# Up of both halves as seven block products, with three products of down and worg accumulated in PSUM

## The chip, the cores and the metric

One core of one Trainium2 chip runs the kernel. The metric is the device time of one execution in microseconds; beside it the profiled execution has a span (first to last instruction) and a granted clock of TensorE. Below, TensorE is PE, VectorE is DVE, ScalarE is ACT, GpSimd is POOL, and SP issues most DMAs.

## The reference, cut to what matters

Two residual layers on x (8 batches, 128 tokens each, 512 features). Batches 0 to 3 are half 0, batches 4 to 7 are half 1; each half has 512 tokens.

```python
x = x + ffn0(einsum('bsi,boi->bso', x, w0[adapter_ids]))       # dense 512x512, block scales, bias
c = einsum('bsi,oi->bso', x, w1) + bias + lora                 # second layer, first matrix
base = einsum('bsi,oi->bso', c, W_org)
coeffs = softmax((c.mean(axis=1) @ Wq.T) @ keys.T / sqrt(128)) # 8 experts for each batch
h = einsum('bsi,eir->bser', c, lora_down)                      # 8 x 64 = 512 columns
delta = einsum('be,bser,ero->bso', coeffs, h, lora_up)
x = x + base + delta
```

## The kernel before

Everything is fp32. A product of two fp32 matrices is made of three matmuls on parts: each operand is rounded (part `hi`, ACT) and the rest is taken (part `lo`, DVE, function `low`), and `three_passes` (L980, L981, L982) runs hi\*hi, hi\*lo, lo\*hi into one PSUM bank. A bank holds 128 x 512 fp32; there are eight.

Each engine's program is written out by hand; engines meet at semaphores. Up to 91 us the program is untouched by the change but for the waits of four copies. From there on it runs:

- **Down and worg** of both halves together are a product of two-by-two blocks (token halves, feature halves), done as seven block products P1 to P7 (in place of eight) of four output tiles m = 0 to 3 each, on the banks `LOWER` and `UPPER`; a tile is 6 matmuls, a product 24. PE's order is P1, P2, P6, P5, P3, P7, P4. DVE adds products from PSUM to tiles in SBUF: `make_d0` (d0 = P1 + P2: the h of half 0), `make_v` (v = P1 + P6), `make_w` (w = v + P5), `make_d1` (d1 = w + P3: the h of half 1), all at L783. ACT copies P1 and P7 out (`copy_p1` L526, `copy_p7` L531).
- **The coefficients** are small steps beside P2 and P6: `query`, `scores`, softmax, `spread` on PE, with DVE and ACT between.
- **split_h** scales h by coefficients (one per batch and expert, 128 x 128 pieces) into hi (ACT, L545) and lo (DVE, L843).
- **Up** (`stage_u`) is dense: for each half four output tiles of 12 matmuls, the last tile of half 1 in two halves of 256 tokens. Half 0 accumulates on the banks that hold P4.
- **The adds.** POOL issues DMAs that add the residual x1 (L384) and then P7 (L389) to the tiles `total[h][m]` in SBUF; `added[h][m]` counts both. DVE's last step for a tile (`add_total`, L853) waits for both adds and adds the PSUM bank; SP then stores the tile (L352).

Of the kernel before, what the change touches and what calls it, by code (L numbers as in the profile page):

```python
# [40 lines left out]
P = 128  # L41


def adaln_ffn_program(nc, xT, adapter_ids, labels, w0, wd, wd_scale, bias0, w1, bias1,
# [54 lines left out]
    def bank_user_before(g):  # L99
# [29 lines left out]
    out_tiles = [[(m, UPPER[m], 0, HB) for m in range(KT)],  # L129
                 [(m, LOWER[m], 0, HB) for m in range(KT - 1)]  # L130
                 + [(KT - 1, LOWER[-1], 0, HB // 2), (KT - 1, UPPER[0], HB // 2, HB)]]
    tiles_before = [0, KT]

    with ExitStack() as ctx:
# [52 lines left out]
        h_of = [y_pair, c_pair]  # L187
# [38 lines left out]
        p1_sb = in_slots(up0, up1)  # L226
        v_sb, d0_sb, w_sb = p1_sb, in_slots(s1, s2), in_slots(a22, a12)
        d1_sb, p7_sb = [c_raw[1][:, m, :] for m in range(KT)], in_slots(a21, a11)
        total = [v_sb, w_sb]

# [20 lines left out]
        out_stored = [sem(f"out_stored{i}") for i in range(sum(map(len, out_tiles)))]  # L251
# [18 lines left out]
        d0_ready, v_ready, w_ready, d1_ready = sem("d0_ready"), sem("v_ready"), sem("w_ready"), sem("d1_ready")  # L270
        added = [[sem(f"added{h}_{m}") for m in range(KT)] for h in range(HALVES)]
        h_hi, h_lo = sem("h_hi"), sem("h_lo")
# [38 lines left out]
        def _(sp):  # L311
# [37 lines left out]
            for h in range(HALVES):  # L349
                for n, (m, _, b0, b1) in enumerate(out_tiles[h], tiles_before[h]):  # L350
                    sp.wait_ge(out_ready, n + 1)
                    sp.dma_start(out[h, m, :, b0:b1, :], by_batch(total[h][m])[:, b0:b1, :]).then_inc(out_stored[n], 16)  # L352
# [5 lines left out]
        def _(pool):  # L358
# [34 lines left out]
        def _(act):  # L393
# [127 lines left out]

            def copy_p1(m):

                act.wait_ge(product_done, products_to["P1"] + m + 1)
                act.wait_ge(up_lo, CHUNKS)
# [737 lines left out]
```

## Time and profile before

| | |
|---|---|
| Time, median of 3 runs (lowest to highest) | 152.08 us (151.93 to 155.84) |
| Time of the profiled execution | 152.18 us |
| Its span | 150.5 us |
| PE, DVE, ACT, POOL busy share | 97%, 68%, 48%, 17% |

The time lies 1.68 us above the span in the profiled execution. A matmul's row lasts longer than the step to the next one, since they are pipelined: the cost of one in a stream is the distance of two starts. Where an engine's rows stand without a gap, it waited for nothing.

### The profile page before, as it was taken

To read this page: it belongs to the slowest core of one execution; us is meant where nothing else is said; L and a number is where in the kernel's file an instruction comes from. 1 tells how busy PE (TensorE), PEld (TensorE's weight loads), DVE (VectorE), ACT (ScalarE), POOL (GpSimd) and SP (SyncE) were. 2 spreads that over 40 slices of the span, in tenths; PEclk is the share of its full clock that TensorE was granted. 3 is DMA by queue.
4 is the path that set the end of the run, shared out by engine and by line. 5 is a ranking of instruction groups with operands and counts; after the bars stand their busy time and mean duration, and the time that the engine had idled before them with its cause. 6 is when DMAs were issued, how large, how long until landed. Compare 5 with 4: busy or idle time off the path is not lost.

```text
span 150.5 us, 2174 instructions
## 1 busy us (share of the span) xinstructions
PE 145.3 (97%) x752; PEld 121.2 (81%) x752; DVE 102.1 (68%) x174; ACT 72.4 (48%) x133; POOL 26.1 (17%) x40
## 2 busy tenths in 40 slices
PE   5999999999999999999999999999999999999992
PEld 2299999889898888788897888778888888888892
DVE  1001699779997992799999777659999991013251
ACT  2001469596888953846377953373385940000000
POOL 2000002262150000000000000000049956800000
PEclk9999999999999999999999999999999999999999
DMA  3899999999988200000000000000009999999763
GB/s 73 263 316 417 410 407 403 395 392 364 357 323 258 101 4 0 0 0 0 0 0 0 4 0 0 0 0 0 4 0 122 134 134 143 174 183 224 201 246 121
DMA packets 12508, 23.24 MB, mean 154 GB/s; under 512 B 1616, under 2 KB 5968, under 8 KB 12496
## 3 DMA queue, kind: packets, MB, share of 16 engines
q1 hardware_dynamic: 6048, 17.57, 31.5%
q0 software_dynamic: 5872, 5.25, 23.5%
q10 hardware_dynamic: 576, 0.27, 0.9%
q8 instruction: 6, 0.10, 0.3%
q14 instruction: 6, 0.05, 0.1%
HBM read 16.79 MB, written 2.10 MB: 126 GB/s over the span
## 4 chain that ended last, share of the span: by engine, by line
PE 87%; DMA 6%; SPq 4%; issue 1%; DVE 0%; DVEq 0%
PE bank L980 27%; PE bank L981 26%; PE bank L982 26%; DMA staged<-w 6%; PE bank L1087 3%; SPq L328 2%; PE bank L1028 1%; PE bank L1012 1%; PE bank L1101 1%; SPq L333 1%; PE bank L1159 1%; SPq L323 0%; PE bank L1172 0%; SPq L341 0%; DVE staged L853 0%
## 5 line engine op out<-in xcount | busy, mean ns | idle before, releaser
L384 POOL DMA_DIRECT2D staged<-x x8 | 10.5, 2975 | 66.0 <-DVE staged L783 66.0
L980 PE MATMUL bank<-y_hi,wd_hi 128*128 128x256 f32 (+1 forms) x64 | 21.9, 341 | 0.0
L982 PE MATMUL bank<-y_hi,wd_lo 128*128 128x256 f32 (+1 forms) x64 | 21.5, 336 | 0.0
L981 PE MATMUL bank<-y_lo,wd_hi 128*128 128x256 f32 (+1 forms) x64 | 21.5, 336 | 0.0
L853 DVE TENSOR_TENSOR staged<-bank,staged 128x512 f32<-128x512 f32 (+1 forms) x9 | 5.5, 630 | 18.1 <-DMA staged<-staged 15.3
L644 DVE TENSOR_TENSOR y_lo<-bank,y_hi 128x512 fp32r<-128x512 f32 x8 | 5.5, 687 | 17.3 <-ACT y_hi L438 17.3
L980 PEld LDWEIGHTS bank<-y_hi,wd_hi 128*128 128x128 f32 x64 | 12.1, 189 | 1.9 <-DVE y_lo L644 0.7
L1012 PEld LDWEIGHTS bank<-x,staged 128*128 128x128 f32 x96 | 10.9, 192 | 2.8 <-issue 2.8
L982 PEld LDWEIGHTS bank<-y_hi,wd_lo 128*128 128x128 f32 x64 | 12.1, 189 | 1.3
L981 PEld LDWEIGHTS bank<-y_lo,wd_hi 128*128 128x128 f32 x64 | 12.1, 190 | 1.2
L980 PE MATMUL bank<-x1s_hi,w_hi 128*128 128x512 f32 x32 | 12.6, 393 | 0.0
L981 PE MATMUL bank<-x1s_lo,w_hi 128*128 128x512 f32 x32 | 12.5, 390 | 0.0
L982 PE MATMUL bank<-x1s_hi,w_lo 128*128 128x512 f32 x32 | 12.5, 389 | 0.0
L1012 PE MATMUL bank<-x,staged 128*128 128x128 f32 x96 | 11.4, 277 | 0.9 <-DMA staged<-w 0.9
L389 POOL DMA_DIRECT2D staged<-staged x8 | 10.9, 1476 | 3.3 <-DMA staged<-x 2.9
L438 ACT ACTIVATE y_hi<-bank 128x512 fp32r<-128x512 f32 x8 | 4.7, 589 | 12.7 <-PE bank L1012 10.8
L371 POOL DMA_DIRECT2D lora_a_sb<-lora_a x8 | 4.5, 566 | 35.7 <-issue 35.7
L644 DVE TENSOR_TENSOR worg_lo<-staged,worg_hi 128x1024 fp32r<-128x1024 f32 x8 | 9.6, 1222 | 0.9 <-ACT worg_hi L413 0.9
L446 ACT ACTIVATE x1s_hi<-x 128x512 fp32r<-128x512 f32 x8 | 5.0, 630 | 7.6 <-DVE x L690 7.6
L644 DVE TENSOR_TENSOR down_lo<-staged,down_hi 128x1024 fp32r<-128x1024 f32 x7 | 8.4, 1219 | 0.0
L484 ACT ACTIVATE c_raw<-bank,bias_sb 128x512 f32<-128x512 f32 x8 | 5.5, 687 | 4.5 <-PE bank L1101 4.5
L783 DVE TENSOR_TENSOR staged<-bank,staged 128x512 f32<-128x512 f32 x12 | 7.6, 679 | 0.0
(134 smaller groups left out, 354.0 us busy)
## 6 DMA issues: line engine op xcount, KB each, us to landing
staged<-w SPq DMA_DIRECT2D x18, 512.0 KB, 9.7
staged<-x POOLq DMA_DIRECT2D x8, 256.0 KB, 9.5
staged<-staged POOLq DMA_DIRECT2D x8, 256.0 KB, 10.8
x<-xT SPq DMA_DIRECT2D x7, 256.0 KB, 8.2
out<-staged SPq DMA_DIRECT2D x7, 256.0 KB, 2.2
staged<-wd SPq DMA_DIRECT2D x2, 512.0 KB, 9.8
staged<-worg SPq DMA_DIRECT2D x2, 512.0 KB, 9.1
staged<-down SPq DMA_DIRECT2D x2, 512.0 KB, 9.0
```

What stands on the lines that cost most here:

```text
L384: pool.dma_start(by_batch(total[h][m]), half_x1(h, m), accum_op=ALU.add).then_inc(added[h][m], 16)
L389: pool.dma_start(total[h][m], p7_sb[m], accum_op=ALU.add).then_inc(added[h][m], 16)
L438: nc.scalar.activation(y_pair[0][:, :, at:at + S], turned_in(b)[:, :].rearrange("p (k s) -> p k s", k=KT), ACT.Copy)\
L446: nc.scalar.activation(by_batch(x1_pair[0][:, m, :]), half_x1(h, m), ACT.Copy).then_inc(f_hi, 1)
L484: nc.scalar.activation(c_raw[h][:, m, :], bank[group_bank[g]][:, :], ACT.Identity, bias=bias1_sb[:, m:m + 1]).then_inc(c_raw_ready, 1)
L644: return nc.vector.tensor_tensor(out_lo, value, f32(hi), ALU.subtract)
L783: nc.vector.tensor_tensor(out, bank[product_banks[product][m]][:, :], value, ALU.add).then_inc(ready, 1)
L853: nc.vector.tensor_tensor(total[h][m][:, cols], bank[at][:, cols], total[h][m][:, cols], ALU.add)\
L980: nc.tensor.matmul(acc, s_hi, m_hi, start=first, stop=False)
L981: nc.tensor.matmul(acc, s_hi, m_lo, start=False, stop=False)
L982: return nc.tensor.matmul(acc, s_lo, m_hi, start=False, stop=last)
L1012: last = nc.tensor.matmul(bank[b][:, m * P:(m + 1) * P], staged[n % STAGES][:, at:at + P], x1[:, b, k, :], start=False, stop=k == KT - 1 a ...
```

## The change

- **Up** becomes seven block products too (`UP_PRODUCTS`, function `stage_up`): two output tiles each, two k-steps, three passes, so 12 matmuls of 512 tokens for a product; the second tile of the last product runs as two halves of 256 tokens. Its weights need four sums of blocks (`combine_up` on DVE, `round_up_sums` on ACT, `low_up_sums` on DVE), its activations four differences of scaled h (`subtract_up` on DVE), and h is scaled first (`scale_h`, ACT, both halves) and rounded after (`round_up_acts` on ACT, `low_up_acts` on DVE).
- **P6, P5 and P3** accumulate in PSUM on P1's banks `LOWER` (`ON_TOP`); v and w are copied out by ACT (`copy_v`, `copy_w`) and d1 is read out of the bank by `scale_h(1, t)`. P2, P7 and P4 use `UPPER`. `make_v`, `make_w`, `make_d1` go. P7's tiles wait for d0, and P4's tiles wait for `copy_p7`, since P4 now follows P7 on the same banks.
- **The end**: DVE adds banks to the tiles in nine sums (`sum_up`) and nine last adds (`finish`), both behind `added[h][m]`; PE's up products P6, P5 and P3 wait for some of these. POOL's eight adds of x1 follow v and w in place of w and d1, and its eight adds of P7 come one tile at a time.
- **query** moves behind P2's last tile, `scores` and `spread` behind P6's tiles 0 and 2, and `make_d0` moves up in DVE's list.

The diff, cut to its core:

```diff
-    LOWER, UPPER = [0, 1, 2, 4], [5, 6, 7, MISC]
+    LOWER, UPPER = [0, 1, 2, 4], [MISC, 5, 6, 7]
     PRODUCTS = ["P1", "P2", "P6", "P5", "P3", "P7", "P4"]
-    product_banks = {"P1": LOWER, "P2": LOWER, "P6": UPPER, "P5": LOWER, "P3": UPPER, "P7": LOWER, "P4": UPPER}
+    product_banks = {"P1": LOWER, "P2": UPPER, "P6": LOWER, "P5": LOWER, "P3": LOWER, "P7": UPPER, "P4": UPPER}
+
+    ON_TOP = ("P6", "P5", "P3")
...
+    UP_PRODUCTS = ["P1", "P2", "P6", "P7", "P4", "P5", "P3"]
+    up_products_to = {p: CK * n for n, p in enumerate(UP_PRODUCTS)}
+    up_banks = {"P1": LOWER[:CK], "P6": LOWER[:CK], "P5": LOWER[:CK], "P3": LOWER[:CK], "P7": LOWER[CK:],
+                "P2": UPPER[:CK], "P4": UPPER[CK:]}
...
+        p1_sb = v_sb = in_slots(s1, s2)
+        d0_sb, w_sb, p7_sb = in_slots(a21, a11), in_slots(a22, a12), in_slots(up0, up1)
...
+        h11, h21 = by_k(a21[:, :]), by_k(a11[:, :])
+        h12, h22 = c_raw[1][:, 0:CK, :], c_raw[1][:, CK:KT, :]
+        up_t1, up_t2, up_t3, up_t4 = c_raw[0][:, 0:CK, :], h11, h12, h21
+        up_values = {"P1": h11, "P2": h21, "P6": up_t2, "P7": up_t3, "P4": up_t4, "P5": up_t1, "P3": h22}
+        up_acts_of = {"P1": half_of(c_pair, 1), "P2": half_of(y_pair, 0), "P6": half_of(y_pair, 1),
...
-            for h, tile_ready in enumerate((w_ready, d1_ready)):
+            for h, tile_ready in enumerate((v_ready, w_ready)):
...
-            for m in range(KT):
+            for h, m in ((0, 0), (0, 1), (0, 2), (0, 3), (1, 2), (1, 3), (1, 0), (1, 1)):
                 pool.wait_ge(p7_copied, m + 1)
-                for h in range(HALVES):
-                    pool.wait_ge(added[h][m], 16)
-                    pool.dma_start(total[h][m], p7_sb[m], accum_op=ALU.add).then_inc(added[h][m], 16)
+                pool.wait_ge(added[h][m], 16)
+                pool.dma_start(total[h][m], p7_sb[m], accum_op=ALU.add).then_inc(added[h][m], 16)
...
+            def copy_product(ready, out, product, m):
+
+                act.wait_ge(product_done, products_to[product] + m + 1)
+                nc.scalar.activation(out[m], bank[product_banks[product][m]][:, :], ACT.Copy).then_inc(ready, 1)
...
+            def copy_v(m):
+
+                act.wait_ge(d0_ready, m + 1)
+                copy_product(v_ready, v_sb, "P6", m)
+
+            def copy_w(m):
+
+                act.wait_ge(product_lo, len(WEIGHTS))
+                copy_product(w_ready, w_sb, "P5", m)
...
             def copy_p7(m):
 
-                act.wait_ge(product_done, products_to["P7"] + m + 1)
-                nc.scalar.activation(p7_sb[m], bank[LOWER[m]][:, :], ACT.Copy).then_inc(p7_copied, 1)
+                act.wait_ge(up_sums_lo, CHUNKS)
+                copy_product(p7_copied, p7_sb, "P7", m)
...
+            def scale_h(h, t):
 
                 act.wait_ge(coeffs_ready, 1)
-                act.wait_ge(d1_ready if h else d0_ready, t + 1)
-                act.wait_ge(product_done, products_to["P3" if h else "P6" if t < CK else "P5"] + KT)
+                if h:
+                    act.wait_ge(product_done, products_to["P3"] + t + 1)
+                    act.wait_ge(acts_lo, acts_at["P3", CK - 1])
+                else:
+                    act.wait_ge(d0_ready, t + 1)
+                src, out = (bank[LOWER[t]], c_raw[1][:, t, :]) if h else (d0_sb[t], d0_sb[t])
                 for b in range(HB):
                     cols = slice(S * b, S * (b + 1))
-                    last = nc.scalar.activation(h_of[h][0][:, t, cols], (d1_sb if h else d0_sb)[t][:, cols], ACT.Copy,
+                    last = nc.scalar.activation(out[:, cols], src[:, cols], ACT.Copy,
                                                 scale=coeffs[:, t, HB * h + b:HB * h + b + 1])
-                last.then_inc(h_hi, 1)
+                last.then_inc(h_scaled, 1)
+
...
+            def round_up_acts(product):
+
+                if product in UP_T_SUMS:
+                    act.wait_ge(up_t_summed, UP_T_SUMS[product])
+                else:
+                    act.wait_ge(h_scaled, {"P1": CK, "P2": KT, "P3": 2 * KT}[product])
+                taken_from = {"P1": "P2", "P2": "P6", "P6": "P5", "P3": "P3", "P7": "P7", "P4": "P4", "P5": "P4"}[product]
+                act.wait_ge(product_done, products_to[taken_from] + KT)
+                nc.scalar.activation(up_acts_of[product][0], up_values[product], ACT.Copy).then_inc(up_acts_hi, 1)
...
+            copy_v(0)
             round_acts("P7", 1)
+            copy_v(1)
             round_acts("P3", 0)
+            copy_v(2)
             round_acts("P3", 1)
-            split_h(0, 0)
-            split_h(0, 1)
-            round_acts("P4", 0)
-            round_acts("P4", 1)
-            split_h(0, 2)
-            split_h(0, 3)
+            copy_v(3)
+            scale_h(0, 0)
+            copy_w(0)
+            round_up_sums(0)
+            copy_w(1)
+            round_up_sums(1)
+            copy_w(2)
+            scale_h(0, 1)
+            copy_w(3)
+            round_up_acts("P1")
+            scale_h(0, 2)
+            scale_h(0, 3)
+            round_up_acts("P2")
+            for k in range(CK):
+                round_acts("P4", k)
+            for t in range(KT):
+                scale_h(1, t)
             for m in range(KT):
-                split_h(1, m)
                 copy_p7(m)
+            for product in UP_PRODUCTS[2:]:
...
+            def sum_up(product, h, m):
+
+                at, cols = {"P1": m, "P6": m - CK, "P7": m, "P5": m}[product], slice(0, TOK)
+                dve.wait_ge(up_done, up_products_to[product] + m % CK + 1)
+                dve.wait_ge(added[h][m], 32)
+                if product == "P7" and h == 0:
+                    dve.wait_ge(up_summed, up_sum_at["P6", 0, m])
...
+                nc.vector.tensor_tensor(total[h][m][:, cols], bank[LOWER[at]][:, cols], total[h][m][:, cols], ALU.add)\
+                    .then_inc(up_summed, 1)
+
+            def finish(n):
+
+                h, m, b0, b1 = OUT_TILES[n]
+                product = {(0, 0): "P2", (0, 1): "P4", (1, 1): "P5", (1, 0): "P3"}[h, m // CK]
...
+                dve.wait_ge(up_done, up_products_to[product] + m % CK + (2 if b0 else 1))
+                dve.wait_ge(added[h][m], 32)
+                sums = {"P2": ("P1", 0, m), "P4": ("P7", 0, m), "P5": ("P7", 1, m), "P3": ("P5", 1, 1)}[product]
+                if product != "P3" or b0:
+                    dve.wait_ge(up_summed, up_sum_at[sums])
+                cols = slice(S * b0, S * b1)
+                nc.vector.tensor_tensor(total[h][m][:, cols], at[:, cols], total[h][m][:, cols], ALU.add)\
+                    .then_inc(out_ready, 1)
...
-            for m in range(KT):
-                make_v(m)
+            for name in ("S2", "S4"):
+                combine_up(name)
+            low_up_sums(0)
             subtract_tile("T4", 0)
             subtract_tile("T4", 1)
-            for m in range(KT):
-                make_w(m)
+            low_up_sums(1)
+            low_up_acts("P1")
             low_acts("P4", 0)
             low_acts("P4", 1)
-            for m in range(KT):
-                make_d1(m)
-            for h in range(HALVES):
-                for t in range(KT):
-                    split_h(h, t)
-            for h in range(HALVES):
-                add_total(h)
+            low_up_acts("P2")
+            for product in ("P5", "P6", "P7", "P4"):
+                subtract_up(product)
+            low_up_acts("P6")
+            low_up_acts("P7")
+            for m in range(CK):
+                sum_up("P1", 0, m)
+            low_up_acts("P4")
+            for m in range(CK):
+                finish(m)
+            low_up_acts("P5")
+            low_up_acts("P3")
+            for m in range(CK, KT):
+                sum_up("P6", 0, m)
+            for m in range(CK, KT):
+                for h in range(HALVES):
+                    sum_up("P7", h, m)
+            for n in range(CK, KT + 1):
+                finish(n)
+            sum_up("P5", 1, 1)
+            for n in range(KT + 1, len(OUT_TILES)):
+                finish(n)
...
-                    pe.wait_ge({"P2": p1_copied, "P5": d0_ready, "P3": v_ready, "P7": w_ready, "P4": d1_ready}[product],
+                    pe.wait_ge({"P6": p1_copied, "P5": v_ready, "P3": w_ready, "P7": d0_ready, "P4": p7_copied}[product],
                                m + 1)
...
-                                            acts_tile(acts_of[product], k), k == 0, closes and k == CK - 1)
+                                            acts_tile(acts_of[product], k), k == 0 and product not in ON_TOP,
+                                            closes and k == CK - 1, product in ON_TOP)
...
+            def free_up_bank(product, m):
+
+                if product == "P1":
+                    pe.wait_ge(h_scaled, KT + m + 1)
+                elif product == "P7":
+                    pe.wait_ge(h_scaled, KT + CK + m + 1)
+                elif product == "P6":
+                    pe.wait_ge(up_summed, up_sum_at["P1", 0, m])
+                elif product == "P5":
+                    pe.wait_ge(up_summed, up_sum_at["P6", 0, CK + m])
+                elif product == "P3":
+                    pe.wait_ge(out_ready, KT + m + 1)
...
+                pe.wait_ge(up_acts_lo, UP_ACTS[product])
+                pair_of, first_col = up_weights_of[product]
+                pieces = [(m, bank[up_banks[product][m]], 0, TOK) for m in range(CK)]
+                if product == "P3":
+                    pieces[1:] = [(1, bank[LOWER[1]], 0, TOK // 2), (1, bank[LOWER[CK]], TOK // 2, TOK)]
+                for n, (m, acc, c0, c1) in enumerate(pieces):
...
+                    starts = product in ("P1", "P7") or n == CK
+                    on_top = product in ON_TOP and n < CK
+                    for k in range(CK):
+                        at = slice(first_col + m * P, first_col + (m + 1) * P)
+                        last = three_passes(acc[:, c0:c1], parts(pair_of, slice(None), k, at),
+                                            parts(up_acts_of[product], slice(None), k, slice(c0, c1)),
+                                            starts and k == 0, k == CK - 1, on_top)
                     last.then_inc(up_done, 1)
...
-            stage_p("P2", after={2: query, 3: scores})
-            stage_p("P6", after={1: spread})
+            stage_p("P2", after={3: query})
+            stage_p("P6", after={0: scores, 2: spread})
             stage_p("P5")
             stage_p("P3")
             stage_p("P7")
             stage_p("P4", closes=False)
-            stage_u(0)
-            stage_u(1)
+            for product in UP_PRODUCTS:
+                stage_up(product)
```

ACT up to the first copy of P7, before (L497 is `round_acts`, L545 `split_h`, L531 the copy of P7; the names are the tiles with their buffer numbers).

```order
L497 ACTIVATE c_hi<-c_raw1 128x512 [waits product_done,c_raw_ready] x2
L545 ACTIVATE y_hi<-staged2,coeffs 128x128 [waits product_done,d0_ready,coeffs_ready]
...
L497 ACTIVATE x1s_hi<-c_raw0 128x512 [waits group_done,t_summed] x2
L545 ACTIVATE y_hi<-staged3,coeffs 128x128 [waits product_done,d0_ready,coeffs_ready]
...
L545 ACTIVATE c_hi<-c_raw1,coeffs 128x128 [waits product_done,d1_ready,coeffs_ready]
L545 ACTIVATE c_hi<-c_raw1,coeffs 128x128 x3
L531 ACTIVATE staged4<-bank0 128x512 [waits product_done]
```

ACT at the same place now, from the wait for the sum S2 to the first copy of P7 (L583 `round_up_sums`, L602 `scale_h`, L614 `round_up_acts`, L525 `round_acts`, L553 copies out of PSUM).

```order
L583 ACTIVATE down_hi<-staged0 128x1024 [waits product_done,up_s_summed]
L553 ACTIVATE staged5<-bank1 128x512 [waits product_done,product_lo]
L583 ACTIVATE w1_hi<-staged1 128x1024 [waits group_done,up_s_summed]
...
L614 ACTIVATE y_hi<-staged6 128x1024 [waits product_done,h_scaled]
L525 ACTIVATE x1s_hi<-c_raw0 128x512 [waits group_done,t_summed] x2
L602 ACTIVATE c_raw1<-bank0,coeffs 128x128 [waits acts_lo,product_done,coeffs_ready]
...
L602 ACTIVATE c_raw1<-bank4,coeffs 128x128 [waits acts_lo,product_done,coeffs_ready]
L602 ACTIVATE c_raw1<-bank4,coeffs 128x128 x3
L553 ACTIVATE staged0<-bank3 128x512 [waits product_done,up_sums_lo]
```

The first copy of P7 stood after one scaled tile of half 1; now it stands after all four, after two sums and after the copies and roundings ahead of them.

PE at P4's first tile, before:

```order
L981 MATMUL bank4<-x1s_lo,down_hi 128x512
L982 MATMUL bank4<-x1s_hi,down_lo 128x512
L980 MATMUL bank5<-x1s_hi,x_parts 128x512 [waits acts_lo,d1_ready,product_lo]
L981 MATMUL bank5<-x1s_lo,x_parts 128x512
L982 MATMUL bank5<-x1s_hi,x_parts 128x512
```

and now (L1106 to L1108 are the three passes):

```order
L1107 MATMUL bank7<-x1s_lo,down_hi 128x512
L1108 MATMUL bank7<-x1s_hi,down_lo 128x512
L1106 MATMUL bank3<-x1s_hi,x_parts 128x512 [waits acts_lo,p7_copied,product_lo]
L1107 MATMUL bank3<-x1s_lo,x_parts 128x512
L1108 MATMUL bank3<-x1s_hi,x_parts 128x512
```

The wait for d1 (DVE) has become a wait for ACT's copy of P7.

DVE behind its last subtraction of up, now (L726 `low_up_acts`, L945 `sum_up`, L961 `finish`):

```order
L726 TENSOR_TENSOR y_lo<-staged4,y_hi 128x1024 [waits up_acts_hi]
L726 TENSOR_TENSOR x1s_lo<-c_raw1,x1s_hi 128x1024 [waits up_acts_hi]
L945 TENSOR_TENSOR staged2<-bank0,staged2 128x512 [waits added0_0,up_done]
L945 TENSOR_TENSOR staged2<-bank1,staged2 128x512 [waits added0_1,up_done]
L726 TENSOR_TENSOR x1s_lo<-staged6,x1s_hi 128x1024 [waits up_acts_hi]
L961 TENSOR_TENSOR staged2<-bank3,staged2 128x512 [waits up_summed,added0_0,up_done]
L961 TENSOR_TENSOR staged2<-bank5,staged2 128x512 [waits up_summed,added0_1,up_done]
```

Before, nothing but the nine adds of `add_total` stood behind the wait for `added`; now operands of PE's later products (here up's P4, P5 and P3) do.

## Rows read from the trace of the kernel before

**Rows 1.** The page: engines' busy time, granted clock in 40 slices, the chain.

```profile
PE 145.3 (97%) x752; PEld 121.2 (81%) x752; DVE 102.1 (68%) x174; ACT 72.4 (48%) x133; POOL 26.1 (17%) x40
PEclk9999999999999999999999999999999999999999
PE 87%; DMA 6%; SPq 4%; issue 1%; DVE 0%; DVEq 0%
```

**Rows 2.** Timeline, PE (start us, us, instruction): first matmuls of P2, P5, P4, up, last tile.

```profile
91.02 0.39 PE L980 MATMUL bank<-c_hi,down_hi 128*128 128x512 f32 x1
...
103.95 0.39 PE L980 MATMUL bank<-y_hi,worg_hi 128*128 128x512 f32 x1
...
120.27 0.39 PE L980 MATMUL bank<-x1s_hi,x_parts 128*128 128x512 f32 x1
...
125.71 0.39 PE L980 MATMUL bank<-y_hi,wd_hi 128*128 128x512 f32 x1
...
144.75 0.28 PE L980 MATMUL bank<-c_hi,wd_hi 128*128 128x256 f32 x1
```

**Rows 3.** The chain's last pieces: start, us, what.

```profile
147.66 0.13 PE bank L982
...
147.89 0.42 DVE staged L853
```

**Rows 4.** Timeline, DVE (start us, us, instruction, idle before it and releaser).

```profile
86.91 0.69 DVE L745 TENSOR_TENSOR c_raw<-c_raw 128x512 f32<-128x512 f32 x1
87.70 0.69 DVE L745 TENSOR_TENSOR y_tok<-c_raw 128x512 f32<-128x512 f32 x1
...
97.70 0.15 DVE L818 TENSOR_REDUCE score_max<-bank 8x1 f32<-8x8 f32 x1 [0.84 <-PE bank L1165]
...
99.07 0.67 DVE L783 TENSOR_TENSOR staged<-bank,staged 128x512 f32<-128x512 f32 x1
...
101.91 1.22 DVE L644 TENSOR_TENSOR w_lo<-staged,w_hi 128x1024 fp32r<-128x1024 f32 x1
103.04 1.28 DVE L783 TENSOR_TENSOR staged<-bank,staged 128x512 f32<-128x512 f32 x2
104.24 1.28 DVE L644 TENSOR_TENSOR x1s_lo<-c_raw,x1s_hi 128x512 fp32r<-128x512 f32 x2
```

**Rows 5.** Timeline, ACT.

```profile
98.33 1.04 ACT L512 ACTIVATE w_hi<-staged 128x1024 fp32r<-128x1024 f32 x1
99.28 0.61 ACT L497 ACTIVATE x1s_hi<-c_raw 128x512 fp32r<-128x512 f32 x1
99.80 1.13 ACT L497 ACTIVATE c_hi<-c_raw 128x512 fp32r<-128x512 f32 x2
...
116.88 1.27 ACT L545 ACTIVATE c_hi<-c_raw,coeffs 128x128 fp32r<-128x128 f32 x4
118.06 0.58 ACT L531 ACTIVATE staged<-bank 128x512 f32<-128x512 f32 x1
118.53 1.27 ACT L545 ACTIVATE c_hi<-c_raw,coeffs 128x128 fp32r<-128x128 f32 x4
```

**Rows 6.** POOL's adds of x1 (L384) and of P7 (L389), by line.

```profile
L384 POOL DMA_DIRECT2D staged<-x x8: 1348/2966/4635, 111.2 to 117.1; - x8
DMA to landing us min/median/max: 4.5/9.5/13.7
...
L389 POOL DMA_DIRECT2D staged<-staged x8: 856/1022/4795, 117.8 to 131.1; - x8
DMA to landing us min/median/max: 8.7/10.8/14.6
```

**Rows 7.** DVE's waits for adds; DMA rate by stretch (last column GB/s).

```profile
DVE staged L853 <- DMA staged<-staged: 15.3, 4, 7.7
...
116.00:120.00 4.00, 4.00 (x19) 3.34 (x18) 4.00 (x16) 4.00 (x13) 4.00 (x6) 1.00 1.26 133
...
136.00:140.00 4.00, 4.00 (x20) 3.30 (x19) 0.82 (x2) 0.00 (x0) 0.00 (x0) 1.00 1.10 228
```

More of the change, by code:

```diff
@@ L250, in adaln_ffn_program @@
         lora_b_in = [sem(f"lora_b_in{i}") for i in range(HB)]
-        out_stored = [sem(f"out_stored{i}") for i in range(sum(map(len, out_tiles)))]
+        out_stored = [sem(f"out_stored{i}") for i in range(len(OUT_TILES))]
         zeros_ready = sem("zeros_ready")
@@ L778, in low_up @@
                 low(lo, by_k(staged[n % STAGES][:, :]), hi).then_inc(up_lo, 1)
-            def plus_bank(out, product, m, value, ready):
-                dve.wait_ge(product_done, products_to[product] + m + 1)
-                nc.vector.tensor_tensor(out, bank[product_banks[product][m]][:, :], value, ALU.add).then_inc(ready, 1)
             def make_d0(m):
@@ new lines, in combine_up @@
+            def combine_up(name):
+                out, a, b, op = {"S1": (up_a22, up_a21, up_a22, ALU.add), "S3": (up_a21, up_a11, up_a21, ALU.subtract),
+                                 "S2": (up_a11, up_a22, up_a11, ALU.subtract),
+                                 "S4": (up_a12, up_a12, up_a11, ALU.subtract)}[name]
+                if name == "S1":
+                    dve.wait_ge(up_lo, CHUNKS)
+                else:
+                    dve.wait_ge(up_s_summed, UP_S_SUMS[name] - 1)
+                nc.vector.tensor_tensor(out, a, b, op).then_inc(up_s_summed, 1)
@@ new lines, in low_up_sums, with subtract_up @@
+            def low_up_sums(c):
+                dve.wait_ge(up_sums_hi, c + 1)
+                hi, lo = (up_s2_s3, up_s4_s1)[c]
+                low(lo, by_k((up0, up1)[c][:, :]), hi).then_inc(up_sums_lo, 1)
+            def subtract_up(product):
+                out, a, b = {"P5": (up_t1, h12, h11), "P6": (up_t2, h22, up_t1), "P7": (up_t3, h22, h12),
+                             "P4": (up_t4, h21, up_t2)}[product]
+                if product == "P5":
+                    dve.wait_ge(h_scaled, KT + CK)
+                    dve.wait_ge(acts_lo, acts_at["P5", CK - 1])
+                elif product == "P6":
+                    dve.wait_ge(h_scaled, 2 * KT)
+                    dve.wait_ge(up_acts_lo, UP_ACTS["P1"])
+                elif product == "P4":
+                    dve.wait_ge(up_acts_lo, UP_ACTS["P2"])
+                if product != "P5":
+                    dve.wait_ge(up_t_summed, UP_T_SUMS[product] - 1)
+                nc.vector.tensor_tensor(out, a, b, ALU.subtract).then_inc(up_t_summed, 1)
@@ L812, in copy_q, with low_up_acts @@
+            def low_up_acts(product):
+                dve.wait_ge(up_acts_hi, UP_ACTS[product])
+                hi, lo = up_acts_of[product]
+                low(lo, up_values[product], hi).then_inc(up_acts_lo, 1)
             def copy_q():
@@ L975, in _, with three_passes @@
+            low_up_acts("P5")
[10 more added lines that the diff above has]
+                finish(n)
         @block.tensor
         def _(pe):
-            def three_passes(acc, stationary, moving, first=False, last=False):
+            def three_passes(acc, stationary, moving, first=False, last=False, on_top=False):
@@ L979, in three_passes @@
                 (s_hi, s_lo), (m_hi, m_lo) = stationary, moving
-                nc.tensor.matmul(acc, s_hi, m_hi, start=first, stop=False)
-                nc.tensor.matmul(acc, s_hi, m_lo, start=False, stop=False)
-                return nc.tensor.matmul(acc, s_lo, m_hi, start=False, stop=last)
+                nc.tensor.matmul(acc, s_hi, m_hi, start=first, stop=False, skip_group_check=on_top)
+                nc.tensor.matmul(acc, s_hi, m_lo, start=False, stop=False, skip_group_check=on_top)
@@ L984, in parts @@
+                return nc.tensor.matmul(acc, s_lo, m_hi, start=False, stop=last, skip_group_check=on_top)
             def parts(two, *at):
@@ L1135, in stage_p @@
                         after[m]()
[L1137 to L1150 removed]
+            def free_up_bank(product, m):
[3 more added lines that the diff above has]
+                    pe.wait_ge(h_scaled, KT + CK + m + 1)
+                elif product == "P6":
+                    pe.wait_ge(up_summed, up_sum_at["P1", 0, m])
[3 more added lines that the diff above has]
+                    pe.wait_ge(out_ready, KT + m + 1)
```

144 lines of the change are left out of this document (72 added, 72 removed).

## The prediction

> **What bounds the kernel now.** I read the page first. PE is busy for 97% of the span, it makes 87% of the chain that ended last, and its granted clock is at full speed in all 40 slices [rows 1], which is the level of 2.4 GHz. So the time is the sum of PE's steps, plus a short tail. The timeline of PE gives the price of one step: from P5's first matmul (103.95) to the first of up (125.71) there are four products of 24 matmuls, 21.76 us for 96, so 0.2267 us for one of 512 tokens, and P4's start at 120.27 lies on that grid (72 steps), so there is no gap [rows 2]. The last tile (24 matmuls of 256 tokens) begins at 144.75 [rows 2] and PE's last piece ends at 147.79 on the chain, with DVE's last add at 147.89 [rows 3]: about 0.12 us each. DVE and ACT are not the bound: 68% and 48% [rows 1]. But each has dense stretches, and what matters for the change is whether one of them now comes later than PE.
>
> The sum is made against the profiled execution, 152.18 us (span 150.5, 1.68 around it); the median of the runs shown is 152.08, so the two can be read as one. A difference of 2% is 3.0 us, about what a measurement of this kernel can tell from no change.
>
> **What is removed from PE.** Up before is eight output tiles of 12 matmuls, the last in two halves: 84 of 512 tokens and 24 of 256. Up now is seven products of 12, the last tile in halves: 78 of 512 and 12 of 256. That removes 6 x 0.2267 + 12 x 0.12 = 2.80 us of steps on the path. Accumulating P6, P5 and P3 on P1's banks removes no matmul; it removes 12 additions of 0.60 us on DVE, which was not the bound. So the most that the change can give is 2.80 us, 1.8%.
>
> **What moves at the front, at nothing.** Query, scores and spread still stand once each between P2's start and P5's start, each at a tile's end, so the stretch 91.02 to 103.95 [rows 2] should stay as long. Their cover: query now waits for d0's first tile, which DVE makes at 94.8 to 95.5 (its list is the old one up to there), and P2 ends at 91.02 + 24 x 0.2267 = 96.46, so there is 1 us to spare. Scores come one tile (1.36 us) later than before, and the spread needs the softmax's diagonal: DVE takes its maximum at 97.70 + 1.36 = 99.06 [rows 4], and the diagonal ends near 101.1, while PE reaches the spread at 101.8. If that cover of 0.7 us is gone, PE loses just the excess.
>
> **The wait that is added: P4 behind ACT's copy of P7.** Before, P4's first tile waited for d1 and PE never stood there (120.27 is on the grid). Now it waits for `copy_p7(0)`, and this copy stands at the end of a long list on ACT. I walk it.
>
> DVE first, since ACT waits for the sum S2. Before, 1.37 us passed from the maximum of the scores to the next addition of a product (97.70 to 99.07). Now the maximum is at 99.06 and one addition of d0 (0.60) stands in that stretch, so DVE begins P3's `low_weights` at 101.03. A 128x1024 subtraction costs 1.13 us (101.91 to 103.04), a 128x512 one 0.60 (103.04 to 104.24), and one that needs its predecessor's result 0.79 (86.91 to 87.70) [rows 4]. So S2 begins at 101.03 + 1.13 + 3 x 0.60 + 0.11 (coefficients) + 0.79 + 0.60 + 0.60 = 106.06 and ends 0.69 later, 106.75. ACT's copies before it are through by 106.4, so ACT waits for S2 and starts its rounding at 106.8.
>
> From there ACT has, up to the copy: rounding of 128x1024, 0.95 each (98.33 to 99.28), copies from PSUM 0.47 (118.06 to 118.53), four scaled pieces from SBUF 1.18 (116.88 to 118.06), roundings of 128x512 0.52 (99.28 to 99.80) [rows 5]. The list is two sums of weights (1.90), three copies of w (1.41), three scaled tiles of half 0 (3.54), two roundings for up (1.90), two for P4 (1.04): 106.8 + 9.79 = 116.6. Then come the four scaled tiles of half 1, which read PSUM. No row shows such pieces. The upper bound is the SBUF price, 4 x 1.18 = 4.72; the lower bound takes off what a PSUM source saves on a 128x512 copy (0.52 against 0.47, 0.05 for each of 16 instructions, 0.8): 3.92. The copy itself lasts 0.58 [rows 5]. It ends at 121.1 or 121.9, and PE can go on at 121.2 or 122.0, while it comes to P4 at 120.27. **A stall of 0.9 to 1.7 us.** I take 0.9, as the row of the same source is the nearer one.
>
> P4's other three tiles are not late: a copy costs 0.47 and a tile 1.36. What queues behind the copies on ACT are the roundings for up's later products, below.
>
> **Up's own waits, costed at nothing, with their cover.** With P4 at 121.2, up begins at 126.7 and its seven products begin 2.72 us apart: P1, P2, P6 (132.2), P7 (134.9), P4 (137.6), P5 (140.3), P3 (143.1). DVE's four differences wait for the scaled half 1 (120.5) and take 0.79 + 0.53 each, so they end near 125; the low parts of P6 and P7 follow by 127.5, five us early. P4's rounding on ACT needs x1's buffer, free when the down product P4 ends (126.9), so its low part comes at about 131, P5's near 134, P3's near 135; each has 6 us or more. P5 on top of bank 0 needs `sum_up` of P6 at 136, 4 us early. The tight one is the end: P3's second tile (due 144.4) waits for the add of P5's second tile, which PE ends at 143.1; with 0.27 to DVE's start, 0.36 and 0.69 of DVE, that is 144.4 also. I put 0.1 on it, and 0.1 on the four last stores, which now leave within 2.1 us: **0.2** together (none to 0.5).
>
> All of DVE's sums stand behind `added`. The adds of x1 now follow v and w, from 101 to 112 us, and move 2.1 MB at about 133 GB/s [rows 7], so they have landed by 119. The adds of P7 begin at 121.2 on an empty queue: 4.5 us to landing (the lowest of x1's) [rows 6], then 1.15 to 1.97 us for each further 256 KB (at 228 or 133 GB/s [rows 7]). The first lands at 125.7, the second by 127.7, the eighth by 139.5; DVE asks for them at 128.4, 129.7 and 143.3.
>
> **The sum.** 152.18 - 2.80 + 0.9 + 0.2 = **150.5 us**.
>
> **The rivals.**
>
> *No stall at P4.* If DVE's list or ACT's pieces are quicker than their rows by 0.9 us in sum, the copy is in time: 152.18 - 2.80 + 0.2 = 149.6. For it speaks that half 1's pieces have no row; against it that ACT's list is counted from rows and leaves 0.9 us to be found.
>
> *The adds of P7 land late, and DVE holds PE.* In the trace before they took 8.7 to 14.6 us, median 10.8 [rows 6], and DVE stood 15.3 us for them [rows 7], which cost PE nothing there. Now PE's up products wait for DVE's sums. With 10.8 us the first add lands at 132.0: P6's first tile (due 132.2) starts at 132.8, the second loses 0.2, and DVE, 10 us of listed work from the add that P5's second tile waits on, frees P3's second tile near 145.4 in place of 144.4. That is 1.2 us more, 151.8. Beyond it each us of delay is a us of time: 14.6 gives 155.6, slower than before. It decides from 11.2 us between issue and landing. For it speaks the median; against it that those adds queued behind x1's, issued 111.2 to 117.1 [rows 6] and landing until 128, while now the queue is empty 2 us before. A row of POOL bears on it too: one issue of P7's adds lasted 4.8 us beside a busy DVE, the median 1.0 [rows 6], but x1's eight issues began 0.84 us apart beside the same DVE, so I leave issues at 1.0. The Trainium skill (SBUF — State Buffer, Who interferes with whom) states that a VectorE instruction with two SBUF inputs contends with a GpSimd instruction that reads SBUF, and DVE's differences and low parts have two such inputs just when these adds are issued. By that, were the first two issues held 4.8 us each, the second add would land near 134 and the time be 151.8 as in this rival; by the starts of x1's issues it stays 150.5.
>
> *PE's clock falls in the stall.* No row shows a pause of this length in mid-run, and the clock never left the upper level. At 1.2 GHz P4's 24 matmuls would cost 5.4 us more: 156.0.
>
> **How the numbers follow.** Forecast with a stall of 0.9 to 1.7: 0.60 (150.2 to 151.4). No stall: 0.14 (149.3 to 149.9). Late adds: 0.16, of it 0.05 beyond 155. Clock: 0.03. Other waits unseen here: 0.07. The range 149.4 to 152.3 leaves out the long end of the late adds, the clock and some of the rest. Faster by over 2% (under 149.0) has nearly no case, as 2.80 us is all there is: 0.04. Slower by over 2% (over 155.1): 0.08. Within 2%: 0.88.
>
> **What would show it.** In the profile after: P5's start at about 104; one gap on PE of about a us before the first matmul of P4, released by ACT; up in 78 and 12 matmuls from there with no gap; POOL's eight second adds landing in 4 to 8 us. Wrong would be: a gap at spread, at up's P6 or P5 released by DVE, DVE waiting for adds behind 128 us, a granted clock below full, or no gap at P4.

## The result and the profile after

The kernel after takes 150.39 us (median of four runs, 150.38 to 150.46), the kernel before 152.14 us (four runs, 151.93 to 155.84). The ratio is 0.9891, with a 95% interval of 0.9871 to 0.991: 1% faster. The forecast was 150.5 us, in a range of 149.4 to 152.3. The time came out near the forecast, but three things inside the sum did not: the stall was larger, the end was free, and the start was earlier. (Now and then an execution of any of these kernels meets a lower granted clock by itself and takes longer; the ratios leave out those that lie far off, such as the 155.84.)

The profiled execution takes 150.40 us, with a span of 148.7 us. The page of the kernel after answers to [rows 1]:

```profile
PE 142.8 (96%) x734; PEld 118.6 (80%) x734; DVE 110.0 (74%) x156; ACT 84.3 (57%) x150; POOL 26.1 (18%) x40
...
PE 86%; DMA 6%; SPq 4%; issue 2%; DVE 0%
```

PE is still the bound, with 18 matmuls fewer. DVE and ACT both do more than before. DVE loses 12 additions, but up's sums, differences and low parts cost it more than that.

The timeline of PE shows the places of [rows 2]: P2, P5, the end of P7, P4, up, and the last tile.

```profile
90.75 0.39 PE L1106 MATMUL bank<-c_hi,down_hi 128*128 128x512 f32 x1
...
103.68 0.39 PE L1106 MATMUL bank<-y_hi,worg_hi 128*128 128x512 f32 x1
...
119.78 0.39 PE L1108 MATMUL bank<-x1s_hi,down_lo 128*128 128x512 f32 x1
121.21 0.47 PE L1106 MATMUL bank<-x1s_hi,x_parts 128*128 128x512 f32 x1 [1.04 <-issue]
121.51 0.39 PE L1107 MATMUL bank<-x1s_lo,x_parts 128*128 128x512 f32 x1
...
126.75 0.39 PE L1106 MATMUL bank<-c_hi,wd_hi 128*128 128x512 f32 x1
...
144.43 0.30 PE L1106 MATMUL bank<-c_hi,w_hi 128*128 128x256 f32 x1
```

From P2's start to P5's it is 12.93 us, the same as before. P5, P3 and P7 are 72 steps of 0.2267 us (16.32), so P4 is due at 103.68 + 16.32 = 120.00. It starts at 121.21 and its first step is 0.07 too long, so up begins 1.31 us later than the unstalled 125.44. From 126.75 to 144.43 there are 78 steps of 0.2267 (17.68 us) and no gap. The name "issue" beside the gap says that the profile found no releaser. The timeline of ACT has it:

```profile
106.44 1.06 ACT L583 ACTIVATE down_hi<-staged 128x1024 fp32r<-128x1024 f32 x1 [0.25 <-DVE staged L881]
...
116.40 4.22 ACT L602 ACTIVATE c_raw<-bank,coeffs 128x128 f32<-128x128 f32 x16
120.40 0.71 ACT L553 ACTIVATE staged<-bank 128x512 f32<-128x512 f32 x1
```

The first row is the rounding of S2, which waits for DVE. The second is the sixteen pieces of half 1, 4.00 us to the next row's start. The third is the first of P7's four copies. It starts 0.4 us after P4 was due and lasts 0.71; PE starts 0.10 us after its end at 121.11.

At the end, the timeline of DVE (its first sum of up, and its last add), and POOL's adds of P7 by line:

```profile
128.31 0.69 DVE L945 TENSOR_TENSOR staged<-bank,staged 128x512 f32<-128x512 f32 x1 [1.57 <-PE bank L1108]
...
146.07 0.42 DVE L961 TENSOR_TENSOR staged<-bank,staged 128x256 f32<-128x256 f32 x1 [0.29 <-PE bank L1108]
```

```profile
L417 POOL DMA_DIRECT2D staged<-staged x8: 881/2062/3270, 121.4 to 125.2; - x8
DMA to landing us min/median/max: 3.4/6.8/9.9
```

DVE's sums wait for PE alone. The adds, which took a median of 10.8 us to land in [rows 6], take 6.8 now. DVE's last add is 1.82 us earlier than in [rows 3], which is the whole difference of the two spans.

The sum of the differences between the two profiled executions: -2.80 (matmuls) + 1.31 (stall) - 0.27 (earlier start) + 0 (end) = -1.76, against -1.78 measured.

### The profile page after: what moved, and what is told of

Its sections match the earlier page's. It is cut to its first block, busy times and chain, and to the rows that moved or that the text cites. A ratio compares the mean times of both kernels' runs of the same rounds, so it can differ in the third digit from the quotient of the medians.

```text
span 148.7 us, 2168 instructions
## 1 busy us (share of the span) xinstructions
PE 142.8 (96%) x734; PEld 118.6 (80%) x734; DVE 110.0 (74%) x156; ACT 84.3 (57%) x150; POOL 26.1 (18%) x40
## 4 chain that ended last, share of the span: by engine, by line
PE 86%; DMA 6%; SPq 4%; issue 2%; DVE 0%
PE bank L1106 27%; PE bank L1107 26%; PE bank L1108 26%; DMA staged<-w 6%; PE bank L1213 3%; SPq L358 2%; PE bank L1154 1%; PE bank L1138 1%; PE bank L1227 1%; SPq L363 1%; PE bank L1310 1%; SPq L353 0%; PE bank L1323 0%; SPq L371 0%; DVE staged L961 0%
## 5 line engine op out<-in xcount | busy, mean ns | idle before, releaser
L726 DVE TENSOR_TENSOR y_lo<-bank,y_hi 128x512 fp32r<-128x512 f32 x8 | 5.5, 687 | 17.0 <-ACT y_hi L466 17.0
L1106 PE MATMUL bank<-y_hi,wd_hi 128*128 128x256 f32 (+1 forms) x52 | 17.2, 330 | 0.0
L1107 PE MATMUL bank<-y_lo,wd_hi 128*128 128x256 f32 (+1 forms) x52 | 16.8, 324 | 0.0
L1108 PE MATMUL bank<-y_hi,wd_lo 128*128 128x256 f32 (+1 forms) x52 | 16.8, 324 | 0.0
L1106 PE MATMUL bank<-x1s_hi,w_hi 128*128 128x512 f32 x32 | 12.6, 393 | 0.0
L1108 PE MATMUL bank<-x1s_hi,w_lo 128*128 128x512 f32 x32 | 12.5, 390 | 0.0
L1106 PEld LDWEIGHTS bank<-y_hi,wd_hi 128*128 128x128 f32 x52 | 9.9, 190 | 1.4 <-DVE y_lo L726 0.7
L1108 PEld LDWEIGHTS bank<-y_hi,wd_lo 128*128 128x128 f32 x52 | 9.9, 190 | 0.8
L1107 PEld LDWEIGHTS bank<-y_lo,wd_hi 128*128 128x128 f32 x52 | 9.9, 190 | 0.7
L726 DVE TENSOR_TENSOR worg_lo<-staged,worg_hi 128x1024 fp32r<-128x1024 f32 x8 | 9.6, 1222 | 0.9 <-ACT worg_hi L441 0.9
L726 DVE TENSOR_TENSOR down_lo<-staged,down_hi 128x1024 fp32r<-128x1024 f32 x8 | 9.6, 1221 | 0.4 <-ACT down_hi L583 0.4
L553 ACT ACTIVATE staged<-bank 128x512 f32<-128x512 f32 x16 | 9.0, 620 | 0.5 <-PE bank L1108 0.5
L417 POOL DMA_DIRECT2D staged<-staged x8 | 7.1, 2067 | 8.8 <-ACT staged L553 8.8
L945 DVE TENSOR_TENSOR staged<-bank,staged 128x512 f32<-128x512 f32 (+1 forms) x9 | 5.6, 658 | 3.0 <-PE bank L1108 2.9
```

Source lines behind the costliest of these rows:

```text
L553: nc.scalar.activation(out[m], bank[product_banks[product][m]][:, :], ACT.Copy).then_inc(ready, 1)
L726: return nc.vector.tensor_tensor(out_lo, value, f32(hi), ALU.subtract)
L945: nc.vector.tensor_tensor(total[h][m][:, cols], bank[LOWER[at]][:, cols], total[h][m][:, cols], ALU.add)\
L1106: nc.tensor.matmul(acc, s_hi, m_hi, start=first, stop=False, skip_group_check=on_top)
L1107: nc.tensor.matmul(acc, s_hi, m_lo, start=False, stop=False, skip_group_check=on_top)
L1108: return nc.tensor.matmul(acc, s_lo, m_hi, start=False, stop=last, skip_group_check=on_top)
```

## The experiments

The theory: up's 18 matmuls fewer are worth their full 2.80 us, and the list on ACT in front of `copy_p7(0)` takes 1.3 back; the adds of P7, DVE's load and the end cost nothing. The rivals: PE is not what sets the time, so that removing the stall only moves the wait; the adds of P7 hold something that the timelines do not name; the stall costs more than its length through the clock.

**inter: P7's copies between the scaled tiles.** Each copy goes ahead of one scaled tile of half 1, and the first is thus 4 us earlier in ACT's list.

```diff
             for t in range(KT):
+                copy_p7(t)
                 scale_h(1, t)
-            for m in range(KT):
-                copy_p7(m)
```

> The changed kernel with each copy of P7 put ahead of the scaled tile of half 1 with the same number on ACT. Theory (the gap of PE at P4 is ACT's list ahead of the first copy): the first copy starts near 116.4 in place of 120.4, P4 begins at once behind P7, the 1.3 us (gap and slow first matmul) go: 149.1 us. Rival (what is won at P4 is lost behind it, as the scaled tiles of half 1 end 1.5 to 2 us later on ACT and DVE's differences with them): a gap opens at one of up's products and the time stays 150.4.

Measured: 149.30 us (149.22 to 149.43, six runs). Against the runs of before beside it (median 152.09) it is 2.79 us less; the ratio is 0.978 (0.9729 to 0.9831), in which some runs of before at 153 to 154 count. The timelines of ACT (first copy), of PE (the last matmul of P7, the first of P4) and of DVE (last add):

```profile
116.64 0.60 ACT L553 ACTIVATE staged<-bank 128x512 f32<-128x512 f32 x1
```

```profile
119.95 0.39 PE L1107 MATMUL bank<-x1s_hi,down_lo 128*128 128x512 f32 x1
120.17 0.39 PE L1105 MATMUL bank<-x1s_hi,x_parts 128*128 128x512 f32 x1
```

```profile
144.95 0.42 DVE L960 TENSOR_TENSOR staged<-bank,staged 128x256 f32<-128x256 f32 x1 [0.29 <-PE bank L1107]
```

The gap is gone, nothing took its place, and the gain is the price of the removed matmuls, 2.80, as closely as it can be read. From P5's start to the start of DVE's last add it is 41.10 us, against 42.39 in the kernel after and 43.94 in the kernel before: 1.29 and 2.84 less. This version beats both kernels.

**first: only the first copy moved.** One copy goes ahead of all four scaled tiles, three stay behind them.

```diff
+            copy_p7(0)
             for t in range(KT):
                 scale_h(1, t)
-            for m in range(KT):
+            for m in range(1, KT):
                 copy_p7(m)
```

> The changed kernel with only the first copy of P7 moved ahead of the four scaled tiles of half 1, the other three left behind them. Theory (only the first copy came too late; the others have 1.36 us of a tile more for each 0.48): P4's first tile begins at once, its second (due 121.4) waits 0.2 to 0.3 us for a copy that ends near 121.5: 149.4 to 149.6. Rival (PE needs all four copies earlier): 150 or more.

Measured: 149.83 us (149.82 to 149.92, four runs), ratio 0.984 (0.9808 to 0.9872): 0.2 above the expectation. The timeline of PE shows P4's second tile, due at 121.70:

```profile
122.08 0.50 PE L1107 MATMUL bank<-x1s_hi,x_parts 128*128 128x512 f32 x1 [0.23 <-ACT staged L553]
```

The second copy is 1.36 us less urgent than the first, and here it is late by 0.38. So the wait can be moved from tile to tile, and of the three orders that ran only the one with the copies spread out removes it.

**noadd: without the adds of P7.** POOL's eight issues of them are dropped, and DVE waits for x1's adds alone.

```diff
-            for h, m in ((0, 0), (0, 1), (0, 2), (0, 3), (1, 2), (1, 3), (1, 0), (1, 1)):
-                pool.wait_ge(p7_copied, m + 1)
-                pool.wait_ge(added[h][m], 16)
-                pool.dma_start(total[h][m], p7_sb[m], accum_op=ALU.add).then_inc(added[h][m], 16)
...
-                dve.wait_ge(added[h][m], 32)
+                dve.wait_ge(added[h][m], 16)
```

> The changed kernel without POOL's eight adds of P7 (the output lacks P7), DVE waits for x1's adds alone. Theory (the adds land before they are asked for and cost nothing): 150.4 us, no wait of DVE or PE changes. Rival (they cost by contention with DVE or by their landing): up to 0.5 us faster.

Measured: 150.57 us (150.47 to 152.04, four runs), ratio 0.9885 (0.9815 to 0.9955), so the same time as with them. The first sum of DVE and the gap on PE are where they were:

```profile
128.34 0.69 DVE L941 TENSOR_TENSOR staged<-bank,staged 128x512 f32<-128x512 f32 x1 [1.57 <-PE bank L1104]
```

```profile
121.24 0.47 PE L1102 MATMUL bank<-x1s_hi,x_parts 128*128 128x512 f32 x1 [1.03 <-issue]
```

From P5's start to DVE's last add it is 42.39 us, as with the adds. They cost nothing as they stand. The next two kernels ask whether they could.

**late1 and late: the adds issued later.** POOL waits ahead of the first add of P7 until up's first tile (late1) or third tile (late) is done (late has 3 in place of 1).

```diff
+            pool.wait_ge(up_done, 1)
             for h, m in ((0, 0), (0, 1), (0, 2), (0, 3), (1, 2), (1, 3), (1, 0), (1, 1)):
                 pool.wait_ge(p7_copied, m + 1)
```

> As the late adds, but POOL waits for up's first tile (128.3 us) in place of the third. The first add should land near 131.8 us, the landing of 10.8 us that the prediction priced at 1.2 us, 151.6 us in sum from here. Theory: P6's first tile waits about 0.5 us, the second a little, DVE's list then holds P3's second tile, no fall of the clock: 151.0 to 151.6. Rival (DVE has slack for it): 150.4.

> The changed kernel, but POOL issues the adds of P7 only when up's third tile is done (near 131.2 us in place of 121.4). Theory of the prediction's rival (DVE's sums behind the adds now hold PE): first add landed near 135, DVE's first sum 6 us late, a gap of about 3.3 us at up's P6, time 153.7 us. Rival (as before the change, late adds only make DVE idle): 150.4 to 150.8.

Measured: late1 152.61 us (152.37 to 152.94, ten runs), ratio 1.0029 (1.0015 to 1.0043); late 155.66 us (155.60 to 155.78 in three of four runs; the fourth took 165.63 at a granted clock of 0.958), ratio 1.0197 (1.0121 to 1.0273). Both are later than expected, by 1.0 and 2.0 us. Timelines of late1, DVE (its first sums of P1) and PE (up's P6, and P3's first tile):

```profile
132.27 0.69 DVE L946 TENSOR_TENSOR staged<-bank,staged 128x512 f32<-128x512 f32 x1 [5.31 <-DMA staged<-staged]
133.88 0.69 DVE L946 TENSOR_TENSOR staged<-bank,staged 128x512 f32<-128x512 f32 x1 [0.92 <-DMA staged<-staged]
...
147.79 0.42 DVE L962 TENSOR_TENSOR staged<-bank,staged 128x256 f32<-128x256 f32 x1 [0.29 <-PE bank L1109]
```

```profile
133.11 0.47 PE L1107 MATMUL bank<-y_hi,down_hi 128*128 128x512 f32 x1 [0.53 <-DVE staged L946]
...
144.70 0.47 PE L1107 MATMUL bank<-c_hi,w_hi 128*128 128x512 f32 x1 [0.24 <-DVE staged L962]
```

The first add lands at 132.27, where the rival "late adds" of the prediction had put it (132.0), and PE stands where the rival had it, at up's P6 and at P3 (there at the first tile, not the second). From P5's start to DVE's last add it is 43.88 us, 1.49 more than after; the rival had priced 1.2. The rest of the 2.2 us by which late1 is slower than after, the rival did not have: P5 starts 0.23 later in the profiled run, and 3.1 us pass from DVE's last add to the span's end, against 2.6 in the kernel after. The stores take longer there (median 3.6 us from issue to landing for one of 256 KB, 2.0 after). One reading, which no run tests, is that DVE, no longer in step with PE, finishes its tiles closer together, so that the stores stand behind each other.

In late the wait is longer, and something else comes in. The timeline of PE at up's P6:

```profile
132.09 0.39 PE L1109 MATMUL bank<-y_hi,wd_lo 128*128 128x512 f32 x1
135.71 0.76 PE L1107 MATMUL bank<-y_hi,down_hi 128*128 128x512 f32 x1 [3.24 <-DVE staged L946]
136.27 0.63 PE L1108 MATMUL bank<-y_lo,down_hi 128*128 128x512 f32 x1
136.70 0.63 PE L1109 MATMUL bank<-y_hi,down_lo 128*128 128x512 f32 x1
...
139.34 0.40 PE L1107 MATMUL bank<-y_hi,down_hi 128*128 128x512 f32 x1
```

Behind the pause of 3.24 us a step takes 0.43 us in place of 0.2267: this is the level of 1.2 GHz. Nine steps take 3.63 us (135.71 to 139.34) in place of 2.04, so the clock adds 1.6 us to the pause. The mean granted clock of the three runs is 0.986 to 0.989.

**dose2 and dose: the stall made longer.** Two (dose2) or four (dose) more copies of 128x512, into tiles that nobody reads any more, stand on ACT between the scaled tiles and P7's copies (the diff is dose2's).

```diff
             for t in range(KT):
                 scale_h(1, t)
+            unused = lora_a_sb[:, :, :, :].rearrange("p b k r -> p (b k r)")
+            for out in (unused[:, 0:TOK], unused[:, TOK:2 * TOK]):
+                nc.scalar.activation(out, x1[:, 0, :, :].rearrange("p k s -> p (k s)"), ACT.Copy)
             for m in range(KT):
                 copy_p7(m)
```

> The changed kernel with four more ACT copies of 128x512 (to buffers no longer in use) between the scaled tiles of half 1 and the copies of P7. Theory: ACT's list sets P4's start, so 4 x 0.52 = 2.1 us are added in full: 152.5 us. Rival (the gap has another releaser, or up has slack to take it back): 150.4 to 151.

> As the dose of four, with two more ACT copies of 128x512 ahead of the copies of P7 in place of four. Theory (ACT's list sets P4's start, and only the longer pause of PE, 3.1 us, lowered the clock): the pause is 2.1 us, the clock stays, 1.04 us are added: 151.4 us. Rival (the clock falls after 2.1 us too): 152.5 to 153.5.

Measured: dose 153.99 us (153.98 to 154.16 in three of four runs, at 0.989), ratio 1.009 (1.0015 to 1.0165), and 1.5 above the 152.5 that the extra copies alone would give. Its profiled run is the fourth (157.36, at 0.966), whose clock was low at its start too; there the pause is 3.10 us, with twelve steps of 0.43 behind it, and P4's 24 matmuls take 8.37 us in place of 5.44. The ten runs of dose2 fall into two groups by the granted clock: five at 151.59 to 151.86 us (0.998 to 1.00), five at 152.91 to 153.34 us (0.986 to 0.989). The first group lies 0.3 above the theory's 151.4, the second in the rival's range. The profiled run is of the second. Its timeline of PE from the start of P4:

```profile
122.37 0.47 PE L1109 MATMUL bank<-x1s_hi,x_parts 128*128 128x512 f32 x1 [2.08 <-issue]
...
123.66 0.63 PE L1111 MATMUL bank<-x1s_hi,x_parts 128*128 128x512 f32 x1
124.08 0.63 PE L1109 MATMUL bank<-x1s_hi,x_parts 128*128 128x512 f32 x1
...
127.02 0.39 PE L1110 MATMUL bank<-x1s_lo,x_parts 128*128 128x512 f32 x1
```

The pause is 2.08 us; five matmuls run at full speed behind it, then the next eight take about 0.42 each. Two extra copies on ACT cost their 1.04 us of pause; the clock costs 1.5 more (153.21 against 151.72, the middle run of each group), in half of the executions. The 22 runs of before on the same chip, which have no such pause, all kept 0.997 or more, so chance alone would hardly lower five of ten. On the chip of dose and late, where two of the eleven runs of before had 0.989 and 0.986 without any such pause, all eight of dose and late had 0.989 or less.

The Trainium skill (TensorE: Matmul & The Clock Gate, Part 1: The HAM clock gate) states that the monitor which lowers the clock runs freely and is not reset by a kernel's start. By that, one and the same pause can meet it at another phase in each execution; the two groups of dose2 agree with it, five against five, though no trace here shows the phase.

**twice: twelve matmuls more.** Up's P1 runs its matmuls a second time into the same banks.

```diff
-                    for k in range(CK):
+                    for k in [*range(CK)] * (2 if product == "P1" else 1):
```

> The changed kernel with the 12 matmuls of up's first product run twice (the second run starts the banks anew, so the result is the same): 2.72 us of the 2.80 us that the change took from PE are put back. Theory (PE's steps are the time, wherever they stand): 153.1 us. Rival (ACT's and DVE's work behind it was the bound, and PE has slack in up): 150.4 to 152.

Measured: 153.30 us (153.11 to 153.44, six runs), ratio 1.0071 (1.005 to 1.0093). The stretch from P5's start to DVE's last add is 45.11 us, 2.72 more than after, and 12 x 0.2267 = 2.72. A matmul of up costs its whole step on either side of the count.

**dveload: DVE's twelve additions put back.** On top of inter, twelve additions of 128x512 whose results nobody reads, four at each of the places where the sums v, w and d1 were made before.

```diff
+            def idle_adds(n):
+                for out in unused[n]:
+                    nc.vector.tensor_tensor(out, *[x1[:, b, :, :].rearrange("p k s -> p (k s)") for b in (0, 1)], ALU.add)
...
             low_acts("P3", 1)
+            idle_adds(0)
...
             subtract_tile("T4", 1)
+            idle_adds(0)
...
             low_acts("P4", 1)
+            idle_adds(1)
```

> The kernel with the copies of P7 between the scaled tiles (149.3 us), with twelve more additions of 128x512 on DVE, whose results nobody reads, put where the additions of v, w and d1 stood before the change: four ahead of the sum S2, four behind the differences for P4, four behind P4's low parts. They cost DVE 7.2 us. Theory of the prediction (taking these additions from DVE was worth nothing by itself, as DVE is not the bound): 149.3 to 149.6 us. Rival (the up products could only be hidden because DVE was freed): S2 and with it ACT's list come 2.4 us later, the first copy of P7 near 119 is still in time, but the low parts for up's P6 end near 131.5 where PE asks for them near 131: 150 to 151 us.

Measured: 151.1 us (150.48 to 151.31 in three of four runs; the fourth took 154.70, at 0.989), ratio 0.9918 (0.9889 to 0.9947). In the profiled run P2 starts 0.75 us later than in inter, which the additions, all of them behind it, can't cause; the stretch from P5's start to the last add is 42.18 us against 41.10, 1.08 more. The timelines of ACT (rounding of S2, first copy of P7) and PE (up's P6):

```profile
109.77 1.06 ACT L583 ACTIVATE down_hi<-staged 128x1024 fp32r<-128x1024 f32 x1 [2.66 <-DVE staged L880]
...
119.73 0.57 ACT L553 ACTIVATE staged<-bank 128x512 f32<-128x512 f32 x1
```

```profile
132.77 0.47 PE L1116 MATMUL bank<-y_hi,down_hi 128*128 128x512 f32 x1 [0.35 <-DVE staged L944]
```

DVE's 7.2 us of additions delay S2, on which ACT's list hangs, and show up on PE in small gaps: 0.46 us in sum by P4's start, in P3's tiles, which wait for ACT's copies of w, and 0.63 from up's P6 on. So what the accumulation in PSUM takes from DVE is worth some 1 us in inter's order, read from the stretch of one profiled run. That is neither 0 nor 7.2, and the time fits the rival (150 to 151 us) and not the theory.

## Why the prediction came out as it did, step by step

- **Removed matmuls, -2.80: shown.** inter gains 2.79 with no stall, twice pays 2.72 for 12.
- **The stall behind `copy_p7(0)`, 0.9: right in place and cause, too small.** It measured 1.31, inside the 0.9 to 1.7 that were given. The walk on ACT was good: 16 pieces from PSUM take 4.00 us, close to the chosen end (3.92) and not to the SBUF price (4.72), and S2 is rounded at 106.44, forecast at 106.8 with a start 0.27 later. What was too small: ACT needed 9.96 us from S2's rounding to half 1 where I had summed 9.79, and 0.08 more for the pieces; and the copy's row behind these pieces lasts 0.71, where I had taken the 0.58 of [rows 5]. So the copy ended 1.11 behind P4's due time and not 0.83. PE started 0.10 after it, as I had put, but lost another 0.10 in its first steps, which the sum did not have. inter and first show that the stall is this list and no more.
- **The end, 0.2: wrong, 0.** P3's second tile runs on the grid: the add of DVE that frees it runs from 143.61 to 144.29, and the tile is due at 144.43. And from DVE's last add to the span's end it is 2.6 us in both kernels ([rows 3] and the row at 146.07). Half of that 0.2 stood for stores that crowd; a longer tail, by 0.5 us, shows only in late1, where DVE has fallen behind PE.
- **The start, -0.27: no step had it.** P2 begins at 90.75. The timelines of PE before and after have the difference by 17 us already, where PE waits for DMAs of the first weights in both, far ahead of anything that the change touches:

```profile
17.38 2.02 PE L1012 MATMUL bank<-x,staged 128*128 128x128 f32 x16 [0.17 <-DMA staged<-w]
```

```profile
17.08 2.02 PE L1138 MATMUL bank<-x,staged 128*128 128x128 f32 x16 [0.18 <-DMA staged<-w]
```

  Over the profiled runs of kernels with the same code up to P2, but for dose, P2 begins between 90.75 and 91.67; dose, with a low clock at its start too, at 92.83. The 0.27 lies inside this scatter, and by chance it offset the larger stall.
- **The front, 0: shown.** 12.93 us in both.
- **DVE's twelve additions, worth nothing: half right.** In inter's order, put back, they cost 1.08 us of their 7.2, so a DVE that is not the bound still had work on the way to ACT's list. In the order of the kernel after this was not measured by itself.
- **The adds of P7: in time, as forecast.** They land in 3.4 to 9.9 us, where 4 to 8 was the sign. The rival's mechanism is real, as late1 shows; its condition did not come. The Trainium skill (SBUF — State Buffer, Who interferes with whom) lets a VectorE instruction with two SBUF inputs contend with a GpSimd instruction that reads SBUF. No hold shows here: the eight issues start within 3.8 us (121.4 to 125.2), 0.54 apart, while DVE makes the differences and low parts that have such inputs, and DVE's differences last 1.22 to 1.23 us here and in noadd alike.
- **The clock: rightly a rival, and priced too high.** At 1.04 us of pause all four runs of after kept a granted clock of 0.998 or more. A longer pause does lower it (late, dose2, dose), at a cost of 1.5 to 1.6 us (2.9 in dose's profiled run) and not the 5.4 of all 24 matmuls of P4.

So the forecast of 150.5 rests on a removed cost and a wait that were both read rightly, the wait 0.4 too small. That it lies within 0.1 us of the measurement is luck: three errors, +0.4, -0.2 and -0.27, cancelled.

## What to carry to other kernels

Where PE sets the time, a removed matmul is worth its whole step, and the question is which list of another engine now ends later than PE: walk that list instruction by instruction, with the hand-over to PE at its end (here 0.1 us, and 0.1 in PE's first steps). When a short instruction that PE waits for stands behind long ones that PE does not yet need, putting them alternately can cost nothing; here it gave back the 1.3 us that the change had lost to the stall. A pause on PE is to be priced with its clock: one of 2.1 us cost 1.5 us more than its length in half of the executions.

## What the runs showed of the hardware that was not expected

- PE's clock and the length of a pause in mid-run: 1.04 us did not lower it in any of fourteen runs (after, noadd and twice, at 0.998 or more), 2.08 us did in five executions of ten, 3.10 and 3.24 us in all eight. In late the first matmul behind the pause is slow already; in dose2 the clock falls 1.3 us after the pause has ended.
- ACT's scaled piece of 128x128 takes 0.25 us from PSUM (4.00 for 16) and 0.295 from SBUF [rows 5]. A 128x512 copy right behind sixteen such pieces ends 0.71 us after its start, against 0.58 in [rows 5].
- The same 256 KB add of P7 lands 3.4 to 9.9 us after its issue on an empty queue, against 8.7 to 14.6 behind other adds [rows 6].
